# The second pair's forward wavelet on VectorE, with other step orders in the first slots

## What was changed

The 12 forward steps of the second pair (slot 0) run in VectorE's list instead of GpSimd's. The lists of the first four slots are written anew for all five engines, and steps that do nothing (CHI.17, CLO.17) are gone from the last ones. The steady order of slots 4 to 14 and the order of the last slots is the same. The new lists are shown for slot 0 and the start of slot 1 (removed and added lines both cut there).

```diff
-PE_FIRST = """XT1.0 Q.0 K.0 QR_1.0 QR_2.0 KR_1.0 KR_2.0 V.0 SUM.0 S1_0.0 S1_1.0 XT1.1 S1_2.0 S1_3.0 Q.1 S1_4.0 S1_5.0 K.1
-    S1_6.0 QR_1.1 S1_7.0 KR_1.1 S1_8.0 KR_2.1 S1_9.0 S1_10.0 QR_2.1 S1_11.0 MT.1 V.1 S1_0.1 S1_1.1 S1_2.1
-    S2_0.1 S1_3.1 S2_1.1 S2_2.1 S1_4.1 S2_3.1 S2_4.1 S1_5.1 S1_6.1 S2_5.1 S2_6.1 S1_7.1 PV_0.1 S2_7.1 PV_1.1
+PE_FIRST = """XT1.0 Q.0 K.0 QR_1.0 KR_1.0 QR_2.0 KR_2.0 V.0 SUM.0 S1_0.0 XT1.1 S1_1.0 S1_2.0 S1_3.0 S1_4.0 S1_5.0 S1_6.0
+    S1_7.0 S1_8.0 S1_9.0 S1_10.0 S1_11.0 Q.1 MT.1 K.1 QR_1.1 KR_1.1 KR_2.1 S2_0.1 QR_2.1 S2_1.1 S2_2.1 V.1
+    S1_0.1 S1_1.1 S2_3.1 S2_4.1 S2_5.1 S1_2.1 S2_6.1 S1_3.1 PV_0.1 S2_7.1 PV_1.1 S1_4.1 S2_8.1 S2_9.1 S1_5.1
...
-DVE_FIRST = """XT1.0 STATS1.0 DOTS_0.0 DOTS_1.0 DOTS_2.0 DOTS_3.0 DOTS_4.0 USC.1 SHIFT1.0 LOGITS.0 M_0.0 M_1.0 XT1.1 M_2.0
-    M_3.0 SOFTMAX.0 M_4.0 M_5.0 M_6.0 M_7.0 M_8.0 M_9.0 M_10.0 M_11.0 NEG.1 M_0.1 M_1.1 M_2.1 M_3.1 M_4.1
+DVE_FIRST = """XT1.0 FWD_0.0 FWD_1.0 FWD_2.0 FWD_3.0 FWD_4.0 FWD_5.0 FWD_6.0 FWD_7.0 STATS1.0 FWD_8.0 FWD_9.0 FWD_10.0
+    FWD_11.0 DOTS_0.0 DOTS_1.0 SHIFT1.0 DOTS_2.0 DOTS_3.0 DOTS_4.0 LOGITS.0 M_0.0 M_1.0 M_2.0 M_3.0
+    SOFTMAX.0 M_4.0 M_5.0 M_6.0 M_7.0 M_8.0 M_9.0 XT1.1 M_10.0 M_11.0 NEG.1 M_0.1 M_1.1 STATS1.1 M_2.1 M_3.1
...
-POOL_FIRST = """FWD_0.0 FWD_1.0 FWD_2.0 FWD_3.0 FWD_4.0 FWD_5.0 FWD_6.0 FWD_7.0 FWD_8.0 FWD_9.0 FWD_10.0 FWD_11.0 RSTD1.0
-    BWD_0.1 BWD_1.1 BWD_2.1 BWD_3.1 BWD_4.1 BWD_5.1 BWD_6.1 BWD_7.1 SPLIT_3.0 SPLIT_4.0 BWD_8.1 BWD_9.1
+POOL_FIRST = """RSTD1.0 BWD_0.1 BWD_1.1 SPLIT_3.0 BWD_2.1 BWD_3.1 BWD_4.1 BWD_5.1 SPLIT_4.0 BWD_6.1 BWD_7.1 BWD_8.1 BWD_9.1
+    BWD_10.1 BWD_11.1 BWD_12.1 BWD_13.1 BWD_14.1 BWD_15.1 MASK_0.1 MASK_1.1 MASK_2.1 SPLIT_5.0 MASK_3.1
...
-                elif name == "FWD" and slot.pair and slot.par == 0:
+                elif name == "FWD" and slot.pair and slot.par == 0 and slot.t > 0:
...
             for name, n, slot in steps("DVE"):
-                if name == "USC" and slot.t == 1:
+                if name == "FWD" and slot.t == 0:
+                    if n == 0:
+                        dve.wait_ge(tok_in, 32)
+                    tok_forward(dve, slot, [n])
+                elif name == "USC" and slot.t == 1:
```

More of the change, by code:

```diff
@@ L75 @@
 PV_GROUPS = 4
-PE_FIRST = """XT1.0 Q.0 K.0 QR_1.0 QR_2.0 KR_1.0 KR_2.0 V.0 SUM.0 S1_0.0 S1_1.0 XT1.1 S1_2.0 S1_3.0 Q.1 S1_4.0 S1_5.0 K.1
-    S1_6.0 QR_1.1 S1_7.0 KR_1.1 S1_8.0 KR_2.1 S1_9.0 S1_10.0 QR_2.1 S1_11.0 MT.1 V.1 S1_0.1 S1_1.1 S1_2.1
-    S2_0.1 S1_3.1 S2_1.1 S2_2.1 S1_4.1 S2_3.1 S2_4.1 S1_5.1 S1_6.1 S2_5.1 S2_6.1 S1_7.1 PV_0.1 S2_7.1 PV_1.1
[L92 to L97, removed]
+PE_FIRST = """XT1.0 Q.0 K.0 QR_1.0 KR_1.0 QR_2.0 KR_2.0 V.0 SUM.0 S1_0.0 XT1.1 S1_1.0 S1_2.0 S1_3.0 S1_4.0 S1_5.0 S1_6.0
+    S1_7.0 S1_8.0 S1_9.0 S1_10.0 S1_11.0 Q.1 MT.1 K.1 QR_1.1 KR_1.1 KR_2.1 S2_0.1 QR_2.1 S2_1.1 S2_2.1 V.1
+    S1_0.1 S1_1.1 S2_3.1 S2_4.1 S2_5.1 S1_2.1 S2_6.1 S1_3.1 PV_0.1 S2_7.1 PV_1.1 S1_4.1 S2_8.1 S2_9.1 S1_5.1
+    S1_6.1 S1_7.1 S2_10.1 S1_8.1 XT1.2 S1_9.1 S1_10.1 S1_11.1 S2_11.1 Q.2 PV_2.1 MT.2 PV_3.1 QR_1.2 K.2
+    QR_2.2 KR_1.2 S2_0.2 S2_1.2 V.2 S2_2.2 KR_2.2 S2_3.2 WO.2 S2_4.2 S2_5.2 S1_0.2 S1_1.2 PV_0.2 S1_2.2
+    S2_6.2 S2_7.2 S1_3.2 XT2.2 S2_8.2 S1_4.2 PV_1.2 S1_5.2 S2_9.2 S2_10.2 S1_6.2 F.2 I.2 S1_7.2 PV_2.2
+    S2_11.2 SUM.2 S1_8.2 S1_9.2 X.2 PV_3.2 S1_10.2 XT1.3 S1_11.2 G.2 MT.3 Q.3 K.3 QR_1.3 KR_1.3 S2_0.3
+    QR_2.3 S2_1.3 KR_2.3 S2_2.3 S2_3.3 WO.3 V.3 S2_4.3 S2_5.3 PV_0.3 S2_6.3 S1_0.3 S1_1.3 XT2.3 S2_7.3
+    S1_2.3 S2_8.3 PV_1.3 S1_3.3 F.3 S2_9.3""".split()
 PE_ORDER = """S1_4' I' S1_5' S2_10' S1_6' S2_11' X' S1_7' S1_8' PV_2' S1_9' XT1 S1_10' S1_11' PV_3' Q K QR_1 MT KR_1 G'
@@ L106 @@
     F.17 I.17 G.17 X.17""".split()
[L107 to L112, removed]
+ACT_FIRST = """XT1.0 Q.0 K.0 Q2.0 K2.0 Q3.0 KP_1.0 K3.0 KP_2.0 LN1.0 V.0 EXP3.0 XT1.1 MT.1 Q.1 K.1 Q2.1 K2.1 KP_1.1 K3.1
+    Q3.1 KP_2.1 E_0.1 E_1.1 E_2.1 E_3.1 E_4.1 E_5.1 E_6.1 E_7.1 E_8.1 LN1.1 HALF_0.1 V.1 XT1.2 E_9.1 E_10.1
+    E_11.1 Q.2 MT.2 HALF_1.1 Q2.2 K.2 Q3.2 K2.2 E_0.2 KP_1.2 E_1.2 K3.2 KP_2.2 E_2.2 E_3.2 E_4.2 E_5.2 LN2.2
+    E_6.2 E_7.2 E_8.2 XT2.2 V.2 HALF_0.2 E_9.2 E_10.2 F.2 I.2 LN1.2 E_11.2 EXP3.2 X.2 HALF_1.2 XT1.3 MT.3
+    Q.3 G.2 K.3 Q2.3 K2.3 E_0.3 E_1.3 K3.3 Q3.3 KP_1.3 KP_2.3 E_2.3 E_3.3 CHI.2 E_4.3 E_5.3 LN2.3 E_6.3
+    XT2.3 V.3 E_7.3 E_8.3""".split()
 ACT_ORDER = """HALF_0' F' EXP3' LN1' E_9' I' E_10' E_11' X' XT1 HALF_1' Q K MT Q2 K2 KP_1 G' Q3 K3 E_0 E_1 KP_2 E_2 CHI'
@@ L118 @@
     G.15 E_4.16 E_5.16 CHI.15 E_6.16 E_7.16 E_8.16 HALF_0.16 E_9.16 LN2.16 E_10.16 E_11.16 X.15 XT2.16
-    HALF_1.16 F.16 I.16 LN2.17 G.16 XT2.17 CHI.16 X.16 F.17 I.17 G.17 CHI.17 X.17""".split()
-DVE_FIRST = """XT1.0 STATS1.0 DOTS_0.0 DOTS_1.0 DOTS_2.0 DOTS_3.0 DOTS_4.0 USC.1 SHIFT1.0 LOGITS.0 M_0.0 M_1.0 XT1.1 M_2.0
-    M_3.0 SOFTMAX.0 M_4.0 M_5.0 M_6.0 M_7.0 M_8.0 M_9.0 M_10.0 M_11.0 NEG.1 M_0.1 M_1.1 M_2.1 M_3.1 M_4.1
[L122 to L125, removed]
+    HALF_1.16 F.16 I.16 LN2.17 G.16 XT2.17 CHI.16 X.16 F.17 I.17 G.17 X.17""".split()
+DVE_FIRST = """XT1.0 FWD_0.0 FWD_1.0 FWD_2.0 FWD_3.0 FWD_4.0 FWD_5.0 FWD_6.0 FWD_7.0 STATS1.0 FWD_8.0 FWD_9.0 FWD_10.0
+    FWD_11.0 DOTS_0.0 DOTS_1.0 SHIFT1.0 DOTS_2.0 DOTS_3.0 DOTS_4.0 LOGITS.0 M_0.0 M_1.0 M_2.0 M_3.0
+    SOFTMAX.0 M_4.0 M_5.0 M_6.0 M_7.0 M_8.0 M_9.0 XT1.1 M_10.0 M_11.0 NEG.1 M_0.1 M_1.1 STATS1.1 M_2.1 M_3.1
+    M_4.1 SHIFT1.1 M_5.1 M_6.1 M_7.1 M_8.1 M_9.1 XT1.2 M_10.1 HALF_0.1 M_11.1 NEG.2 STATS1.2 USC.1 HALF_1.1
+    NORM.1 WO.2 STATS2.2 M_0.2 SHIFT1.2 SHIFT2.2 M_1.2 M_2.2 M_3.2 M_4.2 XT2.2 DOTS_0.2 M_5.2 DOTS_1.2
+    DOTS_2.2 DOTS_3.2 DOTS_4.2 HALF_0.2 M_6.2 M_7.2 C_0.2 LOGITS.2 SOFTMAX.2 M_8.2 M_9.2 M_10.2 M_11.2 XT1.3
+    NEG.3 HALF_1.2 NORM.2 C_1.2 WO.3 STATS2.3 SHIFT2.3 M_0.3 CLO.2 M_1.3 XT2.3 STATS1.3""".split()
 DVE_ORDER = """M_2' HALF_0' SHIFT1' LOGITS' SOFTMAX' M_3' M_4' C_0' M_5' M_6' M_7' M_8' M_9' XT1 M_10' M_11' NEG HALF_1'
@@ L131 @@
     WO.16 STATS2.16 SHIFT2.16 CLO.15 HALF_0.16 XT2.16 HALF_1.16 NORM.16 C_0.16 WO.17 STATS2.17 SHIFT2.17
-    C_1.16 XT2.17 CLO.16 C_0.17 C_1.17 CLO.17""".split()
-POOL_FIRST = """FWD_0.0 FWD_1.0 FWD_2.0 FWD_3.0 FWD_4.0 FWD_5.0 FWD_6.0 FWD_7.0 FWD_8.0 FWD_9.0 FWD_10.0 FWD_11.0 RSTD1.0
-    BWD_0.1 BWD_1.1 BWD_2.1 BWD_3.1 BWD_4.1 BWD_5.1 BWD_6.1 BWD_7.1 SPLIT_3.0 SPLIT_4.0 BWD_8.1 BWD_9.1
[L135 to L139, removed]
+    C_1.16 XT2.17 CLO.16 C_0.17 C_1.17""".split()
+POOL_FIRST = """RSTD1.0 BWD_0.1 BWD_1.1 SPLIT_3.0 BWD_2.1 BWD_3.1 BWD_4.1 BWD_5.1 SPLIT_4.0 BWD_6.1 BWD_7.1 BWD_8.1 BWD_9.1
+    BWD_10.1 BWD_11.1 BWD_12.1 BWD_13.1 BWD_14.1 BWD_15.1 MASK_0.1 MASK_1.1 MASK_2.1 SPLIT_5.0 MASK_3.1
+    MASK_4.1 MASK_5.1 RSTD1.1 MASK_6.1 MASK_7.1 MASK_8.1 SPLIT_6.0 FWD_0.2 FWD_1.2 MASK_9.1 MASK_10.1
+    MASK_11.1 RSTD1.2 FWD_2.2 FWD_3.2 MASK_0.2 MASK_1.2 FWD_4.2 FWD_5.2 FWD_6.2 MASK_2.2 MASK_3.2 FWD_7.2
+    RSTD2.2 FWD_8.2 MASK_4.2 FWD_9.2 MASK_5.2 FWD_10.2 FWD_11.2 SPLIT_7.0 MASK_6.2 SPLIT_8.0 MASK_7.2
+    SPLIT_9.0 MASK_8.2 MASK_9.2 MASK_10.2 MASK_11.2 BWD_0.3 BWD_1.3 BWD_2.3 BWD_3.3 BWD_4.3 BWD_5.3 BWD_6.3
     BWD_7.3 BWD_8.3 BWD_9.3 BWD_10.3""".split()
@@ L148 @@
     MASK_4.16 MASK_5.16 MASK_6.16 RSTD2.16 MASK_7.16 MASK_8.16 MASK_9.16 MASK_10.16 MASK_11.16 RSTD2.17""".split()
-SP_FIRST = """P_0.0 P_1.0 P_2.0 P_0.1 P_1.1 P_2.1 MT.1 PAIR.1 PIX.2 MT.2 P_0.2 P_1.2 P_2.2 MT.3 P_0.3 P_1.3 P_2.3 PAIR.3
+SP_FIRST = """P_0.0 P_1.0 P_2.0 MT.1 P_0.1 P_1.1 P_2.1 PAIR.1 PIX.2 MT.2 P_0.2 P_1.2 P_2.2 MT.3 P_0.3 P_1.3 P_2.3 PAIR.3
     SPILL.2""".split()
```

## What the kernel has to compute

```python
for _ in range(LEVEL):
    cur, h, v, d = _dwt2(cur)
    details.append((h, v, d))
aw = jax.nn.sigmoid(cur.reshape(B, -1) @ Wa + ba)
rec = cur * aw[:, :, None]
for (h, v, d), (Wd, bd) in zip(reversed(details), det_params):
    flat = jnp.stack([h, v, d], axis=1).reshape(B, -1)
    w = jax.nn.softmax(flat @ Wd + bd, axis=-1)
    rec = _idwt2(rec, h * w[:, 0, None, None], v * w[:, 1, None, None], d * w[:, 2, None, None])
...
h = _L0_tok_ref(x, ...)
h = h + _L0_attn_ref(_layernorm(h, axis=-1), ...)   # 16 heads of 16, causal
h = h + _L0_ffn_ref(_layernorm(h, axis=-1), ...)    # scan over the images: f, i, g gates, state c
```

## Baseline

| what | value |
|---|---|
| median of 3 runs | 575.21 us (574.52 to 576.44) |
| profiled execution | 574.07 us, its span 572.3 us |
| PE busy | 480.6 us (84%) |
| DVE busy | 435.2 us (76%) |
| ACT busy | 314.0 us (55%) |
| POOL busy | 288.4 us (50%) |
| mean granted clock of TensorE | 0.962 |

### Profiler output for the unedited kernel

One profiled execution on the slowest core, in us unless ns is written; L12 is line 12 of the kernel. 1 busy time (PEld: TensorE's weight loads), 2 busy tenths in 40 slices (PEclk: granted clock), 3 DMA queues, 4 the chain that ended last, 5 costly groups with the idle time before them and its releaser, 6 DMA issues.

```text
span 572.3 us, 12408 instructions
## 1 busy us (share of the span) xinstructions
PE 480.6 (84%) x4457; PEld 400.7 (70%) x4472; DVE 435.2 (76%) x1582; ACT 314.0 (55%) x659; POOL 288.4 (50%) x484
## 2 busy tenths in 40 slices
PE   0068887999999999999999999998999998998840
PEld 0046666778787878787778878787878887677830
DVE  6757679777988798878887887879887778756266
ACT  0432366465747566565647465746565664654343
POOL 7355677855475636572675447464652230422022
PEclk9997699999999999999999989999999999999885
DMA  7442422060406250533126140614060404010029
GB/s 281 162 116 79 103 61 59 24 181 2 132 2 146 61 131 2 116 89 89 44 53 153 32 100 1 150 38 113 1 135 17 112 1 113 1 40 1 1 38 256
DMA packets 46989, 46.28 MB, mean 81 GB/s; under 512 B 5328, under 2 KB 45392, under 8 KB 46672
## 3 DMA queue, kind: packets, MB, share of 16 engines
q1 hardware_dynamic: 37808, 37.37, 24.0%
q10 hardware_dynamic: 7488, 6.56, 4.6%
q0 software_dynamic: 1632, 1.57, 1.8%
HBM read 9.56 MB, written 6.29 MB: 28 GB/s over the span
## 4 chain that ended last, share of the span: by engine, by line
PE 58%; DVE 20%; ACT 6%; issue 5%; POOL 5%; DMA 3%; SPq 2%; ACTq 0%; DVEq 0%
PE stage L1020 36%; PE s L1120 6%; PE pv L1165 6%; PE s L1146 4%; PE s L1117 3%; PE stage L1014 2%; POOL ln L536 2%; DVE row_max L927 2%; ACT xn L549 2%; SPq L581 2%; DVE xo L985 2%; DVE hidden L881 2%; DVE row_sum L953 1%; DMA tok_x<-x_in 1%; DVE bn L523 1%
## 5 line engine op out<-in xcount | busy, mean ns | idle before, releaser
L698 POOL TENSOR_SCALAR_AFFINE_SELECT probs<-probs 128x256 f32<-128x256 f32 (+1 forms) x192 | 100.1, 530 | 137.1 <-ACT probs L812 134.3
L812 ACT ACTIVATE probs<-s 128x512 f32<-128x512 f32 x192 | 107.6, 599 | 24.4 <-PE s L1146 22.6
L927 DVE TENSOR_REDUCE row_max<-s 128x2 f32<-128x512 f32 x128 | 83.9, 685 | 36.4 <-PE s L1120 36.3
L1020 PE MATMUL stage<-xt_hi,w_hi 128*128 128x256 f32 x320 | 98.8, 309 | 5.3 <-DVE c_lo L861 2.2
L1020 PE MATMUL stage<-xt_hi,w_lo 128*128 128x256 f32 x320 | 91.9, 287 | 0.0
L1020 PE MATMUL stage<-xt_lo,w_hi 128*128 128x256 f32 x320 | 91.7, 287 | 0.0
L782 ACT ACTIVATE gate<-stage,gate_b 128x256 f32<-128x256 f32 x96 | 40.3, 471 | 80.4 <-PE stage L1020 80.4
L1120 PE MATMUL s<-k_stack,q_stack 96*128 96x256 bf16 (+1 forms) x512 | 75.2, 254 | 6.1 <-DMA k_stack<-k_parts 2.3
L935 DVE CUSTOM_DVE_ANT_0 s<-s,mask_qk 128x128 f32<-128x128 f32 x256 | 65.6, 321 | 7.3 <-issue 7.2
L1020 PEld LDWEIGHTS stage<-xt_hi,w_hi 128*128 128x128 f32 x320 | 63.0, 197 | 10.0 <-issue 6.7
L1146 PE MATMUL s<-q_stack,k_stack 98*128 98x256 bf16 (+1 forms) x512 | 66.3, 251 | 3.0 <-ACT probs L812 1.5
(11 more groups left out here) (130 smaller groups left out, 1152.8 us busy)
## 6 DMA issues: line engine op xcount, KB each, us to landing
q_stack<-q_parts SPq DMA_DIRECT2D x96, 128.0 KB, 3.2
k_stack<-k_parts SPq DMA_DIRECT2D x48, 128.0 KB, 3.2
k_stack<-k_parts ACTq DMA_DIRECT2D x48, 128.0 KB, 3.2
tok_x<-x_in SPq DMA_DIRECT2D x8, 512.0 KB, 3.3
hidden<-tok_x SPq DMA_DIRECT2D x60, 64.0 KB, 2.1
out<-xo SPq DMA_DIRECT2D x10, 256.0 KB, 4.8
out<-hidden SPq DMA_DIRECT2D x8, 256.0 KB, 2.7
xo<-weights_in SPq DMA_DIRECT2D x1, 1792.0 KB, 13.5
```

What stands on the lines that cost most here:

```text
L698: pool.affine_select(out=own_keys, in_=own_keys, compare_op=ALU.is_ge, fill=0.0, base=0, pattern=[[0, heads], [1, P]], channel_multiplier= ...
L812: act.activation(probs[:, n % PROB_RING, :], s2[:, n % 2, :], ACT.Exp, scale=SCALE)\
L927: dve.tensor_reduce(row_max[:, 1, 2 * n - 8:2 * n - 6], s1[:, n % S1_RING, :].rearrange("p (h k) -> p h k", h=2), AX_X, ALU.max)\
L1020: last = pe.matmul(dst, lhs, rhs, start=(clear and n == 0), stop=(n == len(terms) - 1), skip_group_check=not clear)
```

## Measured

The edit cost 0.57% of the run time.

| | before | after |
|---|---|---|
| median of 10 runs each | 574.87 us | 578.17 us |
| ratio of the times, 95% interval | | 1.0057, 1.0038 to 1.0076 |
| profiled execution, its span | 574.07 us, 572.3 us | 577.37 us, 575.6 us |
| POOL busy | 288.4 us | 278.5 us |
| DVE busy | 435.2 us | 437.5 us |

A forecast was written before the change was run, and what follows sets the result against it. In the first two slots no engine is full: VectorE, stacking transfers and TensorE take turns, TensorE's order deciding who waits. Earlier maxima against later image 1 stacks sum to a 0 to 2 us gain, likeliest 1 us: 574.2 us, between 571.3 and 577.2.

The forecast's parts named there:

- The forward wavelet takes 4.3 us on VectorE and is on the chain.: Second pair, slot 0: forward wavelet falls from 7.5 us on GpSimd to about 4.3 us on VectorE, which idles for it.
- the 3 us: Slot 0: the dot products should begin about 3 us earlier with the forward wavelet on VectorE.
- Little of it reaches the end, since a transfer releases the first scores of image 0, and the projections stay where they are.: Slot 0: little of the 3 us reaches the end; a k_stack transfer, hanging on unmoved projections, releases first scores at 43.84.
- the 1 us that was given as the most: Slot 0: the backward wavelet starts at most 1 us earlier, as the pair's softmax still stands after M_3.
- The maxima of image 0 come 1 to 1.5 us earlier.: VectorE: row maxima less interrupted with image 1's Q and K later; negated maxima, at 57.41, come 1 to 1.5 us earlier.
- The gap behind them shrinks by as much.: VectorE, behind image 0's negated maxima: the 3.81 us gap should shrink by the same 1 to 1.5 us.
- The stacks of image 1 come 1 to 2 us later.: Transfers stacking image 1's q and k: some 1 to 2 us later, counted against the gain.
- Slots 2 and 3 trade steps of the same durations.: Lists of slots 2 and 3: steps of equal durations change places; no gain or loss given.
- The strongest way to the other side: Late Q and K leave TensorE nearly idle, lower-clocked; image 1's stacks 3 us late, never made good: 577.5 us; slower: chance 0.22.

## Review

### Why the prediction was wrong

The prediction had a gain of 0 to 2 us, likeliest 574.2 us; the kernel took 578.17 us beside 574.87, above its range of 571.3 to 577.2 us.

**The main cause.** The new order of TensorE brings the first scores of image 1, whose row maxima are taken next, at 67.15 us instead of 61.79. VectorE, which has to find their row maxima, stands idle for 12.44 us between the maxima of image 0 and those of image 1, where it stood for 3.81 us before. Two places in the new list do it. Q and K of image 1 follow all twelve score banks of image 0, so Q starts at 53.73 instead of 47.06 and the transfers that stack q and k are issued 7.6 us later (58.21 instead of 50.61). And the first three banks of image 0's second scores, together with V, now stand ahead of the first score bank of image 1. Each alone, put into the kernel before, costs as much as the whole change or more: Q and K late 579.76 us (ratio 1.0107), the scores behind the second scores 580.80 us (1.0086), beside 574.9 to 575.0 us. Taking only the first away from the changed kernel left it at 578.47 us, for then the second holds the scores, until 68.30 us. Taking both away, and two small steps of VectorE back to a later place that this order needs, gave 575.11 us, ratio 1.0026 (0.9994 to 1.0059), with all else of the change in place. Without the move of those two steps it was 581.39 us (1.0100), for then VectorE waits 4.14 us for a small step of GpSimd.

That the two holds can cost the loss is shown; how much of it they are in the changed kernel is shown less sharply. At 140 us the changed kernel is 4.6 us behind the kernel before, and with both holds away it is still 2.9 us behind. Of what is left, 1.6 us stand in the trace at the negated maxima of image 0, which end at 60.27 instead of 58.68, and VectorE then waits 2.30 us in the middle of image 1's maxima, for the transposes of image 2, which the new order puts ahead of the last two; neither was tried alone.

Point by point:

- *The forward wavelet takes 4.3 us on VectorE and is on the chain.* Right on the price: first level 1.28 + 1.29 us, all of it 4.10 us. The dot products began only 1.0 us earlier instead of 3. The reading behind the 3 us was wrong: VectorE was idle for 5.08 us of GpSimd's 7.5, and in the rest it did its part in transposing image 0 (0.69 us) and 0.95 us of statistics. Now the first puts off the start of the forward steps by 1.3 us and the second stands among them. A cost of moving work to an engine with a list is where in the list it can stand.
- *Little of it reaches the end, since a transfer releases the first scores of image 0, and the projections stay where they are.* Right in the main: 43.36 instead of 43.84, held by a transfer. The remainder steps of Q and K were not left where they were, though (the first of K now stands ahead of the second of Q). The 0.5 us are no gain that can be counted on: with the forward steps alone moved the scores came at 43.93, and in the three kernels that were made from the changed one, with the same start, at 43.91 to 44.33. The backward wavelet starts at 48.62 instead of 49.65, the 1 us that was given as the most. The forward steps alone on VectorE gave 575.47 us beside 574.97, ratio 1.0014 (0.9993 to 1.0036).
- *The maxima of image 0 come 1 to 1.5 us earlier.* Right, and more: 2.4 us, 55.03 instead of 57.41.
- *The gap behind them shrinks by as much.* This is the step that failed. The gap of 3.81 us was read as a fixed delay behind the negated maxima. It ends when the scores of image 1 are there. Before, these started right behind V, at 61.79, and V behind the transposes of the negated maxima, so an earlier maximum would have helped, by some 1.2 us at the most: the last stacking transfer was issued at 56.76, and the slowest of that stretch landed 3.8 us after its issue began (an estimate from these two). With Q and K late and the scores behind three other banks it helps nothing, and the gap grew by 8.6 us to 12.44 us.
- *The stacks of image 1 come 1 to 2 us later.* Mis-sized. They are issued 7.6 us later, and the scores that need them start 5.4 us later. Q's delay of 6.7 us is that of the eight more banks it now waits for, which go at VectorE's pace (pairs of reductions start at 48.45, 50.05 and 51.66 us, so some 0.8 us a bank), and SyncE then issues nine stacking transfers one by one, from 58.21 to 64.18, behind the transfer of the maxima.
- *Slots 2 and 3 trade steps of the same durations.* Not contradicted: the lag behind the kernel before is 5.5 us at the negated maxima of image 1 and 4.6 us from 140 us on, so these slots gave 0.9 us back; with both holds away it went from 3.6 to 2.9 us, and with these slots as before and Q and K late it stayed at 5.5 us.
- *The strongest way to the other side* named one of the two holds, the late Q and K, at 3 us and 577.5 us; it should have been the likeliest case. The order was in the lists, and the timeline had SyncE's issue times beside it. The other hold, the first scores of image 1 behind three banks of second scores, is in no step of the prediction.

TensorE's clock is an alternative that the runs don't remove altogether. In 43 to 56 us its granted clock is 0.55 after and 0.74 before, in 56 to 68 us 0.78 and 0.58, in 68 to 83 us 0.76 and 1.00: time-weighted 27.9 us of full speed against 31.6. With the scores behind the second scores alone it is 29.9 us, and with both holds away 29.9 us too (0.62, 0.66 and 0.93), while the first has image 1's negated maxima at 82.72 and the second at 80.42 us. So the clock in this stretch does not explain this difference.

The executions give its weight over the whole kernel. Those of the kernel before with a mean granted clock of 0.965 to 0.971 took 570.7 to 573.8 us, those with 0.956 or 0.957 took 575.8 to 576.6 us. With 0.957 to 0.960 the kernel before took 575.2 to 576.0 us (nine executions, median 575.6), the changed one 577.4 to 581.1 us (six, median 577.7). So at an equal clock about 2.1 of the 3.3 us stay, and the rest goes with a lower clock of the changed kernel, whether by its order or not. The medians of the runs without one hold and without both are part clock too: with only Q and K put back seven of ten executions had 0.956 or 0.957, with both holds away eight of ten had 0.962 to 0.965. With 0.962 or 0.963 the first took 575.9 and 576.1 us and the second 574.9 to 577.1 us (five, median 575.2), less than 1 us apart where the medians are 3.4 us apart. Beside the kernel before, the kernel with both holds away is 0.3 us slower at this clock (median 574.9 of seven executions), and with 0.965 or 0.966 it took 573.5 to 574.7 us (three) where the kernel before took 572.2 to 573.8 us (five).

### What to carry to other kernels

Between engines with fixed lists, ask of every step that was moved back what the *next* image's first step needs, and follow it through transfers: projections that feed a stack of transfers belong ahead of work that another engine paces. When one hold is taken away and nothing moves, look for a second that ends at nearly the same time before giving the theory up; here two holds ended 0.7 us apart, and each put alone into the kernel before showed it best. A gap in the chain of waits isn't a delay to be shifted; find what ends it. And compare executions at the same granted clock before a few tenths of a per cent between medians are put down to an edit.

### What the runs showed of the hardware

Two small VectorE steps took up to seven times their usual time while GpSimd was at work. The negated maxima (32 elements a partition) took 0.18 us at best; with the forward steps alone on VectorE the two instructions were, on VectorE and on GpSimd:

```profile
57.84 0.92 DVE L877 TENSOR_SCALAR neg_max_parts<-row_max 128x32 bf16<-128x32 f32 x1
58.80 1.20 DVE L880 SCALAR_TENSOR_TENSOR neg_max_parts<-row_max,neg_max_parts 128x32 bf16<-128x32 f32 x1
```

```profile
57.47 2.48 POOL L442 TENSOR_TENSOR tok_t<-tok_c 128x512 f32<-128x512 f32 x2
60.03 2.51 POOL L447 TENSOR_TENSOR tok_x<-tok_t 128x512 f32<-128x512 f32 x2
```

GpSimd's two instructions of 1.24 us each end at about 58.7 and 59.95, and VectorE's end at 58.76 and 60.00: each small step ends with the GpSimd instruction beside it. Of the 1.4 us by which that run's negated maxima were late, 0.74 us are the first step's (0.92 us against 0.18); the other 0.66 us were there before it, as the last three reductions start at 55.83 instead of 55.17. The Trainium skill, page "SBUF — State Buffer", section "Who interferes with whom", says that a VectorE instruction with two SBUF inputs contends with a GpSimd instruction that reads SBUF, that the shared pair of ports is an exclusive lock, and that the order of issue decides who blocks; this trace agrees for the second step (1.20 us, ended with GpSimd's). The first step, with one input, was held as well; what held it no run here shows. In the changed kernel the same pair took 0.18 and 0.33 us: GpSimd's instructions beside it were of 0.45 us (two in 0.90 us from 54.42), and the second step ended at 55.36, as the second of these ended at 55.32.

The issue of many small transfers was on the chain: after the change SyncE issues nine stacking transfers in 5.97 us (58.21 to 64.18), about 0.6 us each, and the last lands 3.74 us after its issue begins (63.37) by the chain of waits. The Trainium skill, page "DMA: Bandwidth & Descriptors", section "Issuing engines are not separate DMA queues", calls the time saved by issuing from several engines usually small relative to the transfer. For one transfer the trace agrees (0.6 us against 2.3 to 3.9 us to the landing), but the nine issues in a row take longer than a landing. No run here issued them from more engines.
